# Bias adds and a reciprocal moved between engines in a three-part decoder of 14 layers

## Chip, cores and metric

One Trainium2 chip, eight NeuronCores. Each core works on one sequence of the batch of eight, with no traffic between cores. The time is the device time of the slowest core in microseconds (us). The comparison of kernels uses the median of several executions; the profile shows one execution, on the slowest core.

## What is computed

The input of a core is x, 128 tokens by 128 features, float32, and a context of the same size. Three residual parts follow one another:

```python
for i in range(8):                       # blocks, on _layernorm(x)
    Q = elu(x @ Wq + bq) + 1;  K = elu(x @ Wk + bk) + 1;  value = x @ Wv + bv
    KV = sum_s(K * value);  Ksum = sum_s(K)
    V = Q * KV / (Q * Ksum + 1e-6)
    x = ln(gelu_tanh(V @ Wo + bo) + x)
    x = ln(gelu_tanh(gelu_tanh(x @ W1 + b1) @ W2 + b2) + x)
# then one cross-attention with gates ("context"), not touched here
for i in range(6):                       # layers
    x = windowed_attention(shift_tokens(x)) + x          # 16 heads, window 32
    y = shift_tokens(x);  xn = (y - mean) / sqrt(var + 1e-5) * g + b
    a, gate = split(xn @ W1 + b1)                        # 2 x 341 features
    x = (a * gelu(gate)) @ W2 + b2 + x
```

## The kernel before

All five instruction streams (PE, ACT, DVE, POOL, SP) are written out by hand; each engine works through its own list in order, and semaphores tie them together. Tiles are 128 x 128: features on partitions and tokens along the free axis, except where a norm is taken, which needs tokens on partitions. There is no loop over tiles: one sequence is one tile, so almost everything is one serial chain from the first block to the last layer. All weights of blocks arrive early; a layer's weights come in double-buffered by SP.

**A block** (`attn_block`, twelve microseconds, eight times). PE has put the k and q biases into PSUM banks 0 and 1 ahead of time (`column_biases`: the identity as weights, and one column of biases broadcast over 128 tokens as the moving operand), then multiplies (L331). ACT takes the exponentials (L631), DVE forms K with its sum over tokens `ksum` (L840), Q (L845) and the sum `kvsum` (L849). The kernel writes Q/(Q*Ksum+eps) as (1/Ksum)*(1 - 1/(Q*Ksum/eps + 1)). For that ACT computes `kneg` = -ksum/eps (L633) and `den` = kneg*Q - 1 (L636), DVE takes `rden` = 1/den (L853), and POOL forms `wos`, Wo scaled by kvsum/ksum, by `kpos`, `kinv` (L1090, L1092) and L1097. PE adds a matmul of wos with ones (L342) and one with rden (L344) into bank 3, where a row bias stands already. ACT loads the gelu table (L637) meanwhile and then takes the gelu (L639). DVE adds the residual (L857), takes the norm (`layer_norm`: statistics L820, L822, centring L824, scaling L827), with the root by POOL's pow (L1077); PE transposes (L278) and DVE applies scale and bias (L833). Then the hidden layer: four matmuls (L354) into four banks, four gelus with a bias operand per partition (L644), four matmuls (L359), gelu (L647), and the second norm.

PE fills its waits with matmuls of zeros (`keep_clock`, L284), and in blocks 4 to 7 with products of weights for the later layers (`fold`, L318; ACT copies them out, L625) and fewer zeros.

**A layer** (27 us, six times) ends with the part that the change touches. The attention sum stands in bank 0. ACT copies its first 64 features to `xms` (L789) and DVE the other 64, shifted by a token (L1046), with a semaphore each, then DVE copies the whole to `xmid` (L1048). PE transposes xms (L585) and runs seven zero matmuls; DVE and POOL take the norm; PE transposes back (L278) and puts xmid into bank 0 (L595; in the last layer L592, and the row b2 by L593). Six matmuls (L600) give three gate chunks and then three chunks of a. ACT takes three gelus with bias operands (L793), DVE adds the bias of a and multiplies (L1055), PE multiplies by W2 (L607). ACT and DVE each add b2 while they copy the result to `xs` (L798, L1060), which starts the next layer (L448). ACT loads the gelu table right after xms (L790) and the exponential table after the gelus (L796).

Of the kernel before, what the change touches and what calls it, by code (L numbers as in the profile page):

```python
# [23 lines left out]
S, D = 128, 128  # L24
# [13 lines left out]
FILL_FOLD = 2  # L38
# [3 lines left out]
FILL_XMS, FILL_LN3, FILL_XNF, FILL_UU, FILL_XS, FILL_FIRST = 2, 7, 1, 1, 2, 1  # L42
# [23 lines left out]
HALF_BANKS = [3, 4]  # L66

# [24 lines left out]
KQ_BANKS = [1, 4]  # L92
X_BANK = 1
# [11 lines left out]
R_GATE, R_B2, R_END = RB * BLOCKS, RB * BLOCKS + 8, RB * BLOCKS + 8 + D  # L105
# [31 lines left out]
def program(nc, A):  # L137
    ctx = ExitStack()
    with ctx:
# [21 lines left out]
        ones_col = sb("ones_col", [128, 1])  # L161
# [19 lines left out]
        eluf, den, rden, junk, act1, yy = (sb(n, [128, S]) for n in ("eluf", "den", "rden", "junk", "act1", "yy"))  # L181
        wos = sb("wos", [128, D])
        kneg, kpos, kinv = (sb(n, [128, 1]) for n in ("kneg", "kpos", "kinv"))
# [88 lines left out]
        def _(pe):  # L272
# [25 lines left out]
            def row_bias(bank, at):  # L298

                pe.matmul(bank, ones_row[:, :], rows[:, at:at + D], start=True, stop=False)  # L300

            def fold(n, slot, fill):
# [19 lines left out]
                keep_clock(FILL_FOLD, 5)  # L322

            def attn_block(n):
# [10 lines left out]
                if n == 0:  # L335
                    pe.wait_ge(sem("rows0_in"), 16)
                    pe.wait_ge(sem("consts_made"), 2)
                row_bias(ps[3][:, 0:D], R_BLOCK + RB * n)
# [3 lines left out]
                pe.matmul(ps[3][:, 0:D], ones_col[:, 0:1].to_broadcast([128, S]), wos[:, :], start=False, stop=False)  # L342
# [6 lines left out]
                if n >= FOLD_FROM:  # L349
                    pe.wait_ge(sem("fold_sb"), 2 * (3 * (n - FOLD_FROM) + 2))  # L350
                if n == 0:
                    pe.wait_ge(sem("w1_in0"), 16)
                for c, b in enumerate((6, 7, 0, 1)):
                    pe.matmul(ps[b][:, 0:S], w[:, W_F1 + 128 * c:W_F1 + 128 * c + 128], x1[:, :],  # L354
                              start=True, stop=True).then_inc(sem("h_ps"), 1)
                pe.transpose(ps[4][:, 0:D], x1[:, :], ident[:, :]).then_inc(sem("res_ps"), 1)
# [35 lines left out]
            pe.wait_ge(sem("masks_made"), 7)  # L392
# [139 lines left out]

            def layer(l):
                w = w3[l % SLOTS]
                pe.wait_ge(sem("xs_lo"), l + 1)
                pe.wait_ge(sem("xs_hi"), l + 1)
# [46 lines left out]
                pe.wait_ge(sem("xms_hi"), l + 1)  # L583
                pe.wait_ge(sem("xms_lo"), l + 1)
                pe.transpose(ps[X_BANK][:, 0:D], xms[:, :], ident[:, :]).then_inc(sem("x_ps"), 1)  # L585
                keep_clock(FILL_LN3, 4)
# [30 lines left out]
        def _(act):  # L617
# [10 lines left out]
            def attn_block(n):  # L628
# [67 lines left out]
            act.activation(xs[0:64, :], ps[5][0:64, 0:S], ACT.Copy).then_inc(sem("xs_lo"), 1)  # L696
# [60 lines left out]
            def layer(l):  # L757
# [485 lines left out]
```

## Time and profile before

| what | value |
|---|---|
| median of 3 runs | 281.62 us (281.43 to 281.70) |
| the profiled execution | 281.7 us, span 279.8 us, core 7 the slowest |
| spans of the eight cores | 279.0 to 279.8 us |
| granted TensorE clock | 0.999 on core 0, 1.000 on the others |
| busy: PE, DVE, ACT, POOL | 255.4 (91%), 172.5 (62%), 179.0 (64%), 86.2 us (31%) |
| block 1 | 18.09 to 30.03 us |
| layer 2's norm and gated part | 190.2 to 196.5 us |
| DMA over the span | 83 GB/s of reads |

The span runs from the first to the last instruction; the profiled time is 1.9 us more than it. PE's 91% holds the zero matmuls, which fill waits, so it says little about what bounds the kernel. In the rows below a timeline line reads: start, length, engine, line, operation, output <- inputs, shapes, count, and in brackets how long the engine sat idle and what released it. Several records of one line that touch are merged, with their count.

### The profile page before, as it was taken

To read this page: it belongs to the slowest core of one execution; us is meant where nothing else is said; L and a number is where in the kernel's file an instruction comes from. 1 tells how busy PE (TensorE), PEld (TensorE's weight loads), DVE (VectorE), ACT (ScalarE), POOL (GpSimd) and SP (SyncE) were. 2 spreads that over 40 slices of the span, in tenths; PEclk is the share of its full clock that TensorE was granted. 3 is DMA by queue.
4 is the path that set the end of the run, shared out by engine and by line. 5 is a ranking of instruction groups with operands and counts; after the bars stand their busy time and mean duration, and the time that the engine had idled before them with its cause. 6 is when DMAs were issued, how large, how long until landed. Compare 5 with 4: busy or idle time off the path is not lost.

```text
span 279.8 us, 4756 instructions; the slowest of 8 cores (279.0 to 279.8 us)
## 1 busy us (share of the span) xinstructions
PE 255.4 (91%) x1639; PEld 168.2 (60%) x1639; DVE 172.5 (62%) x523; ACT 179.0 (64%) x522; POOL 86.2 (31%) x158
## 2 busy tenths in 40 slices
PE   7888878899889989899999999999999999999996
PEld 3456454676667766347655765586458545864684
DVE  3553535435353446789469937974896589549853
ACT  2453433567766753379478946895688578756971
POOL 2230313223131300273037204710561057006700
PEclk9999999999999999999999999999999999999999
DMA  4999995040444000000042005100700070000000
GB/s 82 289 327 332 258 318 208 2 131 27 145 157 146 0 2 0 0 4 1 0 139 91 0 2 173 56 2 1 217 13 0 0 229 2 0 4 1 0 2 9
DMA packets 4780, 23.60 MB, mean 84 GB/s; under 512 B 914, under 2 KB 1939, under 8 KB 3220
## 3 DMA queue, kind: packets, MB, share of 16 engines
q1 hardware_dynamic: 4756, 23.29, 26.5%
q8 instruction: 13, 0.21, 0.3%
q14 instruction: 11, 0.09, 0.1%
HBM read 23.23 MB, written 0.07 MB: 83 GB/s over the span
## 4 chain that ended last, share of the span: by engine, by line
PE 60%; DVE 19%; issue 7%; POOL 6%; ACT 6%; DMA 1%; SPq 1%; POOLq 0%; DVEq 0%
PE ps L473 8%; PE ps L501 6%; PE ps L529 5%; PE ps L463 5%; POOL ln_r L1077 4%; PE ps L284 4%; PE ps L600 3%; PE ps L354 3%; PE ps L479 3%; PE ps L278 3%; PE ps L359 3%; DVE stats L820 2%; DVE xn L827 2%; PE ps L514 2%; PE ps L607 2%
## 5 line engine op out<-in xcount | busy, mean ns | idle before, releaser
L284 PE MATMUL ps<-zeros_h 128*128 128x512 bf16 (+1 forms) x199 | 55.0, 388 | 1.0 <-DVE zeros_h L864 1.0
L1077 POOL TENSOR_TENSOR ln_r<-mv,minus_half 128x1 f32<-128x1 f32 x23 | 12.9, 562 | 94.5 <-DVE mv L822 94.5
L1135 POOL TENSOR_TENSOR wf<-wf 128x512 f32<-128x512 f32 (+1 forms) x30 | 31.7, 1055 | 3.4 <-DVE wf L969 2.6
L284 PEld LDWEIGHTS ps<-zeros_h 128*128 128x128 bf16 x199 | 18.7, 102 | 15.6 <-issue 2.4
L529 PE MATMUL ps<-pt,w 128*128 128x128 f32 x192 | 25.0, 278 | 0.0
L473 PE MATMUL ps<-wvo,xs 128*128 128x512 f32 x48 | 24.2, 606 | 0.0
L529 PEld LDWEIGHTS ps<-pt,w 128*128 128x128 f32 x192 | 22.8, 192 | 1.1 <-DVE pt L999 1.1
L960 DVE TENSOR_TENSOR wf<-ps,tabs 128x512 f32<-128x512 f32 x36 | 23.0, 679 | 0.0
L857 DVE TENSOR_TENSOR yy<-act,ps 128x128 f32<-128x128 f32 x16 | 4.6, 288 | 28.0 <-ACT act L647 20.9
L984 DVE TENSOR_REDUCE ps<-ps 128x2 f32<-128x256 f32 x48 | 18.3, 425 | 5.4 <-PE ps L501 5.4
L644 ACT ACTIVATE hh<-ps,par 128x128 f32<-128x128 f32 x32 | 9.1, 368 | 18.3 <-PE ps L354 18.3
L463 PE MATMUL ps<-w,xs 128*128 128x512 f32 x36 | 19.0, 610 | 1.5 <-DVE wf L969 1.5
L1130 POOL TENSOR_SCALAR ss<-ss 128x4 f32<-128x4 f32 (+1 forms) x24 | 5.6, 233 | 47.5 <-DVE ss L967 47.5
L720 ACT ACTIVATE w<-ps 128x512 f32<-128x512 f32 x24 | 14.4, 601 | 8.2 <-PE ps L473 8.2
L501 PEld LDWEIGHTS ps<-qkt 64*128 64x128 f32 x192 | 12.6, 186 | 11.0 <-ACT qkt L727 9.2
L501 PE MATMUL ps<-qkt 64*128 64x128 f32 x192 | 17.2, 297 | 1.3 <-ACT qkt L727 1.1
L1141 POOL TENSOR_TENSOR wf<-wf,inv 128x256 f32<-128x256 f32 x24 | 14.7, 612 | 10.5 <-ACT inv L716 10.5
L278 PE MATMUL ps<-ident,xn 128*128 128x128 f32 x25 | 8.3, 332 | 7.6 <-DVE xn L827 6.7
L479 PE MATMUL ps<-ident,wf 128*128 128x128 f32 x96 | 15.1, 279 | 0.0
L278 PEld LDWEIGHTS ps<-ident,xn 128*128 128x128 f32 x25 | 3.5, 140 | 19.1 <-DVE xn L827 19.0
L318 PE MATMUL ps<-wf 64*128 64x128 f32 x192 | 13.9, 285 | 0.0
L479 PEld LDWEIGHTS ps<-ident,wf 128*128 128x128 f32 x96 | 10.3, 140 | 5.2 <-POOL wf L1141 3.6
(204 smaller groups left out, 571.5 us busy)
## 6 DMA issues: line engine op xcount, KB each, us to landing
w<-in_w_dram SPq DMA_DIRECT2D x6, 1557.0 KB, 8.9
wf<-in_wf_dram SPq DMA_DIRECT2D x6, 1024.0 KB, 5.8
w<-in_w_dram SPq DMA_DIRECT2D x7, 768.0 KB, 14.8
w<-in_w_dram SPq DMA_DIRECT2D x1, 512.0 KB, 6.1
qks<-in_qk_scale_dram SPq DMA_DIRECT2D x1, 384.0 KB, 20.8
cst<-in_consts_dram SPq DMA_DIRECT2D x1, 320.0 KB, 8.1
w<-in_w_dram SPq DMA_DIRECT2D x2, 64.0 KB, 3.4
w<-in_w_dram SPq DMA_DIRECT2D x1, 128.0 KB, 3.8
```

What stands on the lines that cost most here:

```text
L278: pe.transpose(ps[5][:, 0:S], xn[:, :], ident[:, :]).then_inc(sem("xnt_ps"), 1)
L284: pe.matmul(ps[bank][:, 0:128 * parts].rearrange("p (h t) -> p h t", h=parts), zeros_h[:, :], zeros_h[:, :].unsqueeze(1).to_broadcast([128 ...
L463: pe.matmul(ps[(t + 1) % 2][:, :], xs[:, :], w3[l % SLOTS][:, W_QK + 512 * t:W_QK + 512 * t + 512], start=True, stop=True).then_inc(by("qk ...
L473: pe.matmul(ps[V_BANKS[t]][:, :], xs[:, :], wvo[:, l, 4 * t:4 * t + 4, :].rearrange("p h f -> p (h f)"), start=True, stop=True).then_inc(b ...
L479: m = pe.transpose(ps[2 + t % 2][:, 128 * i:128 * i + 128], a3[t][:, 2 * i:2 * i + 2, :].rearrange("p a e -> p (a e)"), ident[:, :])
L501: m = pe.matmul(ps[S_BANKS[t % 2][p]][:, S * j:S * j + S], qkt[t % 2][f, j, :], qkt[t % 2][f, 2 + j, :], start=False, stop=True, skip_grou ...
L529: m = pe.matmul(ps[0][:, 0:S], v3[:, 4 * t + h, :], pt3[t % 2][:, h, :], start=False, stop=(t == QUADS - 1 and h == 3))
L960: dve.tensor_tensor(dst[t][:, :, :].rearrange("p (c h) e -> p c h e", c=2), bank, tabs[:, l, i, :, :].unsqueeze(2).to_broadcast([128, 2, 4 ...
L984: st.mark(dve.tensor_reduce(mx[:, p, :], scores, AX.X, ALU.max))
L1077: pool.tensor_tensor(ln_r[:, :], mv[:, 1:2], minus_half[:, :], ALU.pow).then_inc(sem("ln_rstd"), 1)
L1135: pool.tensor_tensor(a, a, b[:, :, ::-1, :], ALU.add).then_inc(by("added", of), 1)
L1141: pool.tensor_tensor(a3[t][:, K_HEADS, :], a3[t][:, K_HEADS, :], inv3[t][:, K_HEADS].unsqueeze(2).to_broadcast([128, 4, DH]), ALU.mult)\
```

## The change

In blocks: the reciprocal is split by tokens. DVE computes den = ksum*Q + eps and its reciprocal for tokens 0 to 95; ACT computes the natural log and exp(-log) for tokens 96 to 127, ahead of its table load. `kpos` is computed by ACT instead of POOL. Signs and the factor eps are moved into constants and the gelu's scale. The four hidden biases are put into PSUM by PE (`hidden_biases`), so that the gelus carry no bias operand. The row bias b2 and the first two hidden biases now stand ahead of the norm's transpose, the other two behind it; the residual's transpose of x1 stands behind the second set of matmuls. Zero matmuls behind L344 go from 7 to 5 in blocks 0 to 3 and from 2 to 0 in blocks 4 to 7. In layers: the root goes from POOL to ACT (log, exp), ahead of its table load; three gate biases and two of the three a biases are put into PSUM by PE (`feed_biases`), and zero matmuls there go from 7 to 2; b2 is added in xmid's copy; the two halves of xs and of xms raise one semaphore.

```diff
+FILL_FOLD = 2, 0, 2
+FILL_LN1 = 5
-FILL_XMS, FILL_LN3, FILL_XNF, FILL_UU, FILL_XS, FILL_FIRST = 2, 7, 1, 1, 2, 1
+FILL_XMS, FILL_LN3, FILL_XNF, FILL_UU, FILL_XS, FILL_FIRST = 2, 2, 1, 1, 2, 1
...
+            def hidden_biases(n, pair):
+                if n >= FOLD_FROM:
+                    pe.wait_ge(sem("fold_sb"), 2 * (3 * (n - FOLD_FROM) + 1 + pair))
+                for c in (2 * pair, 2 * pair + 1):
+                    pe.matmul(ps[H_BANKS[c]][:, 0:S], ident[:, :], par1[:, n, P_F1 + c:P_F1 + c + 1].to_broadcast([128, S]),
+                              start=True, stop=False)
...
                 pe.wait_ge(sem("rden_ready"), n + 1)
+                pe.wait_ge(sem("rden_act"), n + 1)
...
-                fold(n, 1, FILL_LN)
+                fold(n, 1, FILL_LN1)
...
+                pe.wait_ge(sem("act_sb"), 2 * n + 1)
+                row_bias(ps[3][:, 0:D], R_BLOCK + RB * n + D, ones_row)
+                hidden_biases(n, 0)
                 turn_norm(ln_block(n, 0))
-                row_bias(ps[3][:, 0:D], R_BLOCK + RB * n + D)
+                hidden_biases(n, 1)
...
+            def feed_biases(l):
+                for col, b, (o, m) in zip((Q_BG, Q_BG + 1, Q_BG + 2, Q_BA, Q_BA + 1), G_BANKS + A_BANKS[0:2],
+                                          DI_CHUNKS + DI_CHUNKS[0:2]):
+                    pe.matmul(ps[b][0:m, 0:S], ident[:, 0:m], par3[:, l, col:col + 1].to_broadcast([128, S]),
+                              start=True, stop=False)
...
                 pe.transpose(ps[X_BANK][:, 0:D], xms[:, :], ident[:, :]).then_inc(sem("x_ps"), 1)
-                keep_clock(FILL_LN3, 4)
+                feed_biases(l)
+                keep_clock(FILL_LN3, 5)
...
-                    pe.matmul(ps[0][:, 0:D], ones_row[:, :], rows[:, R_B2:R_B2 + D], start=False, stop=False)
...
-                act.activation(kneg[:, :], ksum[:, :], ACT.Copy, scale=-1.0 / EPS_DEN).then_inc(sem("kneg_ready"), 1)
+                act.activation(kpos[:, :], ksum[:, :], ACT.Copy, bias=KSUM_MIN / EPS_DEN, scale=1.0 / EPS_DEN)\
+                    .then_inc(sem("kpos_ready"), 1)
                 act.wait_ge(sem("q_ready"), n + 1)
-                act.wait_ge(sem("kneg_ready"), n + 1)
-                act.activation(den[:, :], qf, ACT.Identity, bias=-1.0, scale=kneg[:, 0:1]).then_inc(sem("den_sb"), 1)
+                act.activation(lden[:, :], qf[:, RS:], ACT.Ln, bias=EPS_DEN, scale=ksum[:, 0:1]).then_inc(sem("lden_sb"), 1)
+                act.wait_ge(sem("lden_sb"), n + 1)
+                act.activation(rden[:, RS:], lden[:, :], ACT.Exp, scale=-1.0).then_inc(sem("rden_act"), 1)
                 act.preload_act_table_set(GELU_TANH_SET)
...
-                    act.activation(hh[:, c, :], ps[b][:, 0:S], ACT.Gelu_apprx_tanh,
-                                   bias=par1[:, n, P_F1 + c:P_F1 + c + 1]).then_inc(sem("h_sb"), 1)
+                    act.activation(hh[:, c, :], ps[b][:, 0:S], ACT.Gelu_apprx_tanh).then_inc(sem("h_sb"), 1)
...
+                norm_rstd(3 + l, ln_layer(l))
                 act.preload_act_table_set(GELU_SET)
...
-                dve.wait_ge(sem("den_sb"), n + 1)
-                dve.reciprocal(rden[:, :], den[:, :]).then_inc(sem("rden_ready"), 1)
+                dve.wait_ge(sem("q_ready"), n + 1)
+                st.mark(dve.tensor_scalar(den[:, :], qf[:, 0:RS], ksum[:, 0:1], EPS_DEN, ALU.mult, ALU.add))
+                st.settle()
+                dve.reciprocal(rden[:, 0:RS], den[:, :]).then_inc(sem("rden_ready"), 1)
...
-                dve.tensor_copy(xmid[:, :], ps[0][:, 0:S]).then_inc(sem("xmid_ready"), 1)
+                dve.tensor_scalar(xmid[:, :], ps[0][:, 0:S], p[:, Q_B2:Q_B2 + 1], None, ALU.add).then_inc(sem("xmid_ready"), 1)
...
+                    if c < 2:
+                        dve.tensor_tensor(uu3[0:m, c, :], ps[b][0:m, 0:S], gl3[0:m, c, :], ALU.mult)\
+                            .then_inc(sem("uu_ready"), 1)
...
-                    dve.tensor_scalar(xs[64:128, 1:S], ps[0][64:128, 0:S - 1], b2[64:128, :], None, ALU.add)\
-                        .then_inc(sem("xs_hi"), 1)
+                    dve.tensor_copy(xs[64:128, 1:S], ps[0][64:128, 0:S - 1])\
+                        .then_inc(sem("xs_ready"), 1)
...
-                pool.tensor_scalar(kpos[:, :], ksum[:, :], KSUM_MIN, None, ALU.max).then_inc(sem("kpos_ready"), 1)
...
-                norm_rstd(ln_layer(l))
```

## Rows read from the trace of the kernel before

**Rows 1.** The page, the chain of work that ended last, its shares by engine.

```profile
PE 60%; DVE 19%; issue 7%; POOL 6%; ACT 6%; DMA 1%; SPq 1%; POOLq 0%; DVEq 0%
```

**Rows 2.** Timeline of block 1, from Q to the output gelu.

```profile
19.41 0.29 DVE L845 SCALAR_TENSOR_TENSOR kqf<-eluf,ps 128x128 f32<-128x128 f32 x1
...
19.73 0.40 ACT L636 ACTIVATE den<-kqf,kneg 128x128 f32<-128x128 f32 x1 [0.27 <-DVE kqf L845]
19.88 0.08 DVE L849 DVE_READ_ACCUMULATOR junk<-ps,par,kqf 128x1 f32 x1
20.15 1.28 ACT L637 ACT_TABLE_LOAD   x1
20.16 0.95 DVE L853 RECIPROCAL rden<-den 128x128 f32<-128x128 f32 x1 [0.20 <-ACT den L636]
...
21.17 0.49 PE L344 MATMUL ps<-wos,rden 128*128 128x128 f32 x2
...
21.70 0.28 ACT L639 ACTIVATE act<-ps 128x128 f32<-128x128 f32 x1 [0.27 <-PE ps L344]
```

**Rows 3.** Instructions grouped by line and shape: count, busy us, mean ns.

```profile
L644 ACT ACTIVATE hh<-ps,par 128x128 f32<-128x128 f32 x32 | 9.1, 368 | 18.3 <-PE ps L354 18.3
...
L857 DVE TENSOR_TENSOR yy<-act,ps 128x128 f32<-128x128 f32 x16 | 4.6, 288 | 28.0 <-ACT act L647 20.9 <-ACT act L639 7.1
...
L1004 DVE RECIPROCAL ri<-rs 128x4 f32<-128x4 f32 x18 | 3.1, 171 | 0.1
```

**Rows 4.** Timeline of block 1, the hidden layer and the column biases.

```profile
24.79 1.16 PE L354 MATMUL ps<-x,w 128*128 128x128 f32 x8
25.32 1.14 ACT L644 ACTIVATE hh<-ps,par 128x128 f32<-128x128 f32 x4 [3.34 <-PE ps L354]
...
25.89 1.10 PE L359 MATMUL ps<-w,hh 128*128 128x128 f32 x8
...
26.83 0.61 PE L296 MATMUL ps<-bkq,ident 128*128 128x128 f32 x4
```

**Rows 5.** Timeline of block 6, the two output matmuls behind fold and fillers.

```profile
80.30 0.39 PE L342 MATMUL ps<-wos,ones_col 128*128 128x128 f32 x2
...
80.53 0.42 PE L344 MATMUL ps<-wos,rden 128*128 128x128 f32 x2
```

**Rows 6.** Timeline of layer 2, from xms to the next layer's xs.

```profile
190.25 0.29 DVE L1046 COPY xms<-ps 64x127 f32<-64x127 f32 x1 [2.41 <-PE ps L529]
...
190.63 0.14 PEld L585 LDWEIGHTS ps<-ident,xms 128*128 128x128 f32 x1 [0.48 <-DVE xms L1046]
...
190.80 1.67 PE L284 MATMUL ps<-zeros_h 128*128 128x512 bf16 x7
...
191.34 0.20 DVE L822 BATCH_NORM_AGGREGATE mv<-stats 128x2 f32<-128x9 f32 x1
...
192.21 0.29 DVE L827 TENSOR_SCALAR xn<-xc,ln_r 128x128 f32<-128x128 f32 x1 [0.29 <-POOL ln_r L1077]
...
192.92 0.41 DVE L833 TENSOR_SCALAR xnf<-ps,par 128x128 f32<-128x128 f32 x1 [0.42 <-PE ps L278]
...
193.91 0.87 ACT L793 ACTIVATE w<-ps,par 128x128 f32<-128x128 f32 x3 [2.10 <-PE ps L600]
194.66 0.86 DVE L1055 SCALAR_TENSOR_TENSOR w<-ps,par,w 128x128 f32<-128x128 f32 x3 [1.33 <-PE ps L600]
...
196.10 0.36 DVE L1060 TENSOR_SCALAR xs<-ps,par 64x127 f32<-64x127 f32 x1 [0.58 <-PE ps L607]
```

**Rows 7.** Timeline of the context's first norm, whose root ACT takes already.

```profile
102.08 0.20 DVE L822 BATCH_NORM_AGGREGATE mv<-stats 128x2 f32<-128x9 f32 x1
...
102.78 0.28 DVE L827 TENSOR_SCALAR xn<-xc,ln_r 128x128 f32<-128x128 f32 x1 [0.18 <-ACT ln_r L664]
```

**Rows 8.** Timeline of the last layer, around its b2 row.

```profile
274.16 0.41 DVE L833 TENSOR_SCALAR xnf<-ps,par 128x128 f32<-128x128 f32 x1 [0.42 <-PE ps L278]
...
275.34 0.87 ACT L793 ACTIVATE w<-ps,par 128x128 f32<-128x128 f32 x3 [2.29 <-PE ps L600]
```

More of the change, by code:

```diff
@@ L180, in program @@
         kf, qf = kqf[:, 0, :], kqf[:, 1, :]
-        eluf, den, rden, junk, act1, yy = (sb(n, [128, S]) for n in ("eluf", "den", "rden", "junk", "act1", "yy"))
+        eluf, rden, junk, act1, yy = (sb(n, [128, S]) for n in ("eluf", "rden", "junk", "act1", "yy"))
+        den, lden = sb("den", [128, RS]), sb("lden", [128, S - RS])
         wos = sb("wos", [128, D])
-        kneg, kpos, kinv = (sb(n, [128, 1]) for n in ("kneg", "kpos", "kinv"))
+        kpos, kinv = (sb(n, [128, 1]) for n in ("kpos", "kinv"))
         ksum, kvsum = sb("ksum", [128, 1]), sb("kvsum", [128, 1])
@@ L296, in column_biases, with row_bias @@
                     pe.matmul(ps[k][:, 0:S], ident[:, :], bkq[:, n, k:k + 1].to_broadcast([128, S]), start=True, stop=False)
-            def row_bias(bank, at):
-                pe.matmul(bank, ones_row[:, :], rows[:, at:at + D], start=True, stop=False)
+            def hidden_biases(n, pair):
[4 more added lines that the diff above has]
+                              start=True, stop=False)
+            def row_bias(bank, at, ones):
+                pe.matmul(bank, ones[:, :], rows[:, at:at + D], start=True, stop=False)
             def fold(n, slot, fill):
@@ L321, in fold @@
                 m.then_inc(sem("fold_ps"), 1)
-                keep_clock(FILL_FOLD, 5)
+                keep_clock(FILL_FOLD[slot], 5)
             def attn_block(n):
@@ L336, in attn_block @@
                     pe.wait_ge(sem("rows0_in"), 16)
[L337 to L338 removed]
+                    pe.wait_ge(sem("consts_made"), 3)
+                row_bias(ps[3][:, 0:D], R_BLOCK + RB * n, minus_row)
                 fold(n, 0, FILL_V if n else FILL_V0)
                 pe.wait_ge(sem("wos_ready"), n + 1)
[L342 removed]
+                pe.matmul(ps[3][:, 0:D], inv_eps[:, 0:1].to_broadcast([128, S]), wos[:, :], start=False, stop=False)
                 pe.wait_ge(sem("rden_ready"), n + 1)
+                pe.wait_ge(sem("rden_act"), n + 1)
                 pe.matmul(ps[3][:, 0:D], rden[:, :], wos[:, :], start=False, stop=True).then_inc(sem("o_ps"), 1)
[L345 removed]
+                fold(n, 1, FILL_LN1)
+                if n == 0:
+                    pe.wait_ge(sem("par_in"), 16)
+                pe.wait_ge(sem("act_sb"), 2 * n + 1)
+                row_bias(ps[3][:, 0:D], R_BLOCK + RB * n + D, ones_row)
+                hidden_biases(n, 0)
                 turn_norm(ln_block(n, 0))
[L347 removed]
+                hidden_biases(n, 1)
                 pe.wait_ge(sem("x1_ready"), n + 1)
[L349 to L350 removed]
                 if n == 0:
                     pe.wait_ge(sem("w1_in0"), 16)
[L353 removed]
+                for c, b in enumerate(H_BANKS):
                     pe.matmul(ps[b][:, 0:S], w[:, W_F1 + 128 * c:W_F1 + 128 * c + 128], x1[:, :],
[L355 to L356 removed]
+                              start=False, stop=True).then_inc(sem("h_ps"), 1)
                 for c in range(FC):
@@ L361, in attn_block @@
                 last.then_inc(sem("f_ps"), 1)
+                pe.transpose(ps[4][:, 0:D], x1[:, :], ident[:, :]).then_inc(sem("res_ps"), 1)
                 if n == 0:
@@ L695, in _ @@
             act.wait_ge(sem("xnt_ps"), LN_LOC + 1)
-            act.activation(xs[0:64, :], ps[5][0:64, 0:S], ACT.Copy).then_inc(sem("xs_lo"), 1)
+            act.activation(xs[0:64, :], ps[5][0:64, 0:S], ACT.Copy).then_inc(sem("xs_ready"), 1)
             def first_squares(l, bank, h, of):
@@ L788, in layer @@
                 act.wait_ge(*at("av_ps", "3b", l))
-                act.activation(xms[0:64, :], ps[0][0:64, 0:S], ACT.Copy).then_inc(sem("xms_lo"), 1)
+                act.activation(xms[0:64, :], ps[0][0:64, 0:S], ACT.Copy).then_inc(sem("xms_ready"), 1)
+                norm_rstd(3 + l, ln_layer(l))
                 act.preload_act_table_set(GELU_SET)
-                for c, ((o, m), b) in enumerate(zip(DI_CHUNKS, (2, 3, 4))):
+                for c, ((o, m), b) in enumerate(zip(DI_CHUNKS, G_BANKS)):
                     act.wait_ge(sem("g3_ps"), 3 * l + c + 1)
-                    act.activation(gl3[0:m, c, :], ps[b][0:m, 0:S], ACT.Gelu,
-                                   bias=par3[0:m, l, Q_BG + c:Q_BG + c + 1]).then_inc(sem("gl_sb"), 1)
+                    act.activation(gl3[0:m, c, :], ps[b][0:m, 0:S], ACT.Gelu).then_inc(sem("gl_sb"), 1)
                 if l < LAYERS - 1:
@@ L797, in layer @@
                     act.wait_ge(sem("f3_ps"), l + 1)
-                    act.activation(xs[0:64, :], ps[0][0:64, 0:S], ACT.Identity, bias=par3[0:64, l, Q_B2:Q_B2 + 1])\
-                        .then_inc(sem("xs_lo"), 1)
+                    act.activation(xs[0:64, :], ps[0][0:64, 0:S], ACT.Copy)\
+                        .then_inc(sem("xs_ready"), 1)
             act.wait_ge(sem("par3_in"), 16)
```

66 lines of the change are left out of this document (34 added, 32 removed).

## Prediction

> **What bounds the kernel now.** I read the chain of work that ended last first. No engine is full: the chain changes engine every few tenths of a microsecond, and PE holds most of it only because it stands in so many links [rows 1]. So this is a latency chain, and an edit is worth what it takes from a link on it. Then I read the timeline of one block of the first four, one of the last four, one layer and the last layer, since all others repeat them, and the groups by shape for prices. In each stretch the reader should look for what released the instruction that follows: that link counts, the rest is cover.
>
> **Part A, the split reciprocal (blocks).** Before, Q ends at 19.70, ACT's den runs to 20.13, DVE's reciprocal to 21.11, PE starts on it at 21.17, and its result is there at 21.66; the gelu starts at 21.70 [rows 2]. After, DVE must finish the accumulator read of kvsum (19.96) and forms den itself. I price that at 0.27: between 0.17, a guess for a very short instruction taken from the 171 ns of the smallest reciprocal, and the 288 ns of a full-width two-operand add [rows 3], near the upper end since 96 of 128 columns remain. Since the read overlaps its successor, den runs from 19.89 to 20.16 and the reciprocal starts about 20.19. The reciprocal costs 171 ns for 4 columns and 953 ns for 128 [rows 2, 3], so 6.3 ns a column, and 171 + 92 x 6.3 = 751 ns for 96. It ends at 20.94 where it ended at 21.11: 0.17 earlier, and PE's result would come at 21.49.
> But the gelu also needs its table. ACT now runs a log over 32 columns with a scale operand, an exp, and only then the load. The old den, 128 columns with a scale operand, took 0.40; a plain 128-column activation takes 0.28 [rows 2]. Taking 96 columns off the first at something under 1 ns each gives 0.32 (bounds 0.24 and 0.40); the exp I put at 0.22 (at most 0.28). So the load starts at 19.73 + 0.32 + 0.04 + 0.22 = 20.31 and ends 1.28 later, at 21.59 to 21.60, where it ended at 21.43 with 0.27 to spare [rows 2]. The gelu starts at 21.62, not at 21.53: the table load takes the place of the reciprocal as the last to arrive. Gain 0.08 a block; bounds 0 and 0.17. That holds for blocks 0 to 3.
> In blocks 4 to 7 PE comes to L342 only at 80.30, held by fold products and two zero matmuls that the change leaves there, and L344 follows 0.23 later [rows 5]; 0.21 is what two fp32 records need (below). Neither DVE nor ACT is last, and an earlier reciprocal brings 0 to 0.02. I take 0. Sum A: 4 x 0.08 = **0.32** (0 to 0.7).
> POOL's kpos goes to ACT into a slot where kneg stood. It feeds kinv and wos, which L342 needs, ahead of L344 in PE's list: cover, unless it came over 0.3 later; cost 0.
>
> **Part B, hidden gelus without bias operand.** L354's eight records take 1.16 us [rows 4] and L344's two 0.49 [rows 2], so one record passes every 0.11 us, and one fp32 matmul, which is two records, every 0.21 to 0.22. The gelus follow at 25.32, but with 368 ns each [rows 3] and 1.14 for four they come (1.14 - 0.368)/3 = 0.257 apart [rows 4]: ACT is slower than PE and its last one ends at 26.46, while PE's last product is there at 25.95. Without the operand a gelu takes 0.28 (L639 in rows 2) and its overlap leaves 0.19 or less between two, so PE sets the pace: the last one starts at 25.98 and ends at 26.26. L359's last matmul waits for just that, so the gain is 0.20 in all eight blocks: **1.60** (0.09 from the shorter last gelu alone, if the spacing stayed, so 0.7, to 0.22 each, so 1.8).
> What it adds: four column matmuls of PE. A column matmul costs as any other, four records in 0.61 with the tail [rows 4], so a pair occupies 0.43. The first pair and the row bias stand where two zero matmuls left, in the wait for the norm. The second pair stands behind the transpose: from the transpose to x1's matmuls DVE is 0.42 idle and then scales for 0.41 (as for xnf in rows 6), 0.88 with the hand-overs, and transpose and pair take 0.11 + 0.43 of it: about 0.3 to spare. In blocks 4 to 7 the first pair waits in addition for ACT's copies of the fold product, and behind that wait stands the norm's transpose, for which DVE waits. ACT takes these copies right behind the gelu, and I count them done before DVE has finished its statistics. Cost 0; without cover 0.2 to 0.4 in each of four blocks. The residual transpose, moved behind L359, is done before the second gelu ends: 0.
>
> **Part C, the root on ACT (layers).** With POOL's pow, xn starts 0.87 after the variance starts (191.34 to 192.21) [rows 6]. With ACT's log and exp in the context's norm it is 0.70 (102.08 to 102.78) [rows 7], by the same code. Gain 0.17 in six layers: **1.02** (0.9 to 1.1). Centring reads PSUM here and takes about 0.35; it ends before the exp does. The table load moves behind the exp: from 192.02 it ends at 193.30, and the first gelu is due at 193.91 - 0.17 = 193.74 [rows 6]: 0.44 of cover.
> On PE, five column matmuls and two zero ones take seven slots of 0.21, as the seven zero ones did; they are issued by 190.80 + 1.50 = 192.30, and xn ends at 192.33 now [rows 6]. Cost 0, but with 0.08 to spare where there was 0.25.
> Here the row and a rule part. In the rows a table load starts 0.02 after the activation ahead of it and costs 1.28 [rows 2]. The Trainium skill (ScalarE: Activation LUTs, What ACT_TABLE_LOAD costs) adds a drain of about 1380 ns to the 1283 ns of a load. The trace doesn't agree: the gelu at 21.70 runs 0.27 behind the load's end. By the page's figure both moved loads would become the bound.
>
> **Part D, the halves of xs and xms.** The b2 operand goes from the xs copies: 0.36 becomes 0.29, the time of the same shape without one [rows 6]. One wait for two halves instead of two saves something: PE started 0.09 behind the end of the xms copy (190.54 to 190.63) [rows 6], and I take 0.03 for xms and 0.02 for xs. xs: 5 x 0.09 = 0.45; xms: 7 x 0.03 = 0.21 with the first xs. Sum **0.66** (0.3 to 0.8). xmid gains an operand (0.36 for 0.29) and ends at 190.93, before the transposed xms is there at about 191.0: 0.
>
> **Part E, the products a x gelu.** Three in 0.86, paced by DVE: 0.34 each, 0.26 apart [rows 6]. Two of them become plain products of 0.29 (as 288 ns in rows 3), and PE's chunks come 0.21 apart, so the third ends 0.08 earlier (0.04 to 0.12): 6 x 0.08 = **0.48**.
>
> **Part F, the b2 row of the last layer.** From xnf to the first gelu it takes 1.18 there (274.16 to 275.34) [rows 8] and 0.99 in layer 2 (192.92 to 193.91) [rows 6]. The row's matmul held PE. Gain **0.19**.
>
> All six lie on the one chain and add: 0.32 + 1.60 + 1.02 + 0.66 + 0.48 + 0.19 = 4.27. Against the profiled execution, 281.7 - 4.27 = 277.4, span 275.5; the median stands 0.08 below that execution, so 277.35, or **277.4**. With every part at its lower end the gain is 3.0, at its upper end 5.0.
>
> **Rivals.**
> (1) The gelus and products lose little: an activation without a named operand may still read a constant operand. Against it: L639 has none and takes 0.28 beside 0.368. If B fell to nothing: 277.4 + 1.6 = **279.0**. Chance 0.10.
> (2) Column matmuls stand in the way of the norm's transpose in the layers. A matmul pair in which weights change each time could take 0.30 instead of 0.21, for which I take L354's first pair (0.49 with its tail in L344, rows 2) as a hint. Five give 1.5, with the fillers 1.93 behind 190.80, so 192.73 against 192.38: 0.35 in six layers, 277.4 + 2.1 = **279.5**. Chance 0.09.
> (3) The slower side: the column matmuls don't overlap at all, since all five take the same weights and a moving operand with step zero. Each then costs two full records, 0.55: the transpose comes 2.75 + 0.43 - 1.58 = 1.60 later in six layers, and x1's matmuls 0.4 later in eight blocks: 277.4 + 9.6 + 3.0 = **290.0**. It decides for slower from 0.37 a column matmul, where the six delays reach 4.27. Against it: L296 is such a matmul and two of them took 0.61 [rows 4]. Chance 0.02.
> (4) The clock falls, as 22 zero matmuls give way. None of the rows shows anything but a granted clock of 1.00. PE's 60% of the chain are 168 us [rows 1]; if a twentieth of that ran at 1.2 instead of 2.4 GHz it would cost 8.4 us: **285.8**. PE is as busy as before by my count. Chance 0.03.
> (5) A table load needs a second length of itself before the next activation. From rows: a load ending 1.28 later delays the gelu of a layer by 192.02 + 2.56 - 193.74 = 0.84 and that of a block by about 1.2: 277.4 + 5.0 + 9.8 = **292.2**. This is the Trainium skill's drain (same page and section). Against it stands the gelu 0.27 behind the load in rows 2. Chance 0.01.
> (6) The change doesn't do what it says for the time: each link that is cut has a second one right behind that I take for cover, and nothing is left: **281.6**. The spare times of 0.08 (transposes in layers) and 0.3 (x1) would have to be wrong everywhere. Chance 0.05, nearly all within 0.2%.
> (7) More than the sum, by shorter waits that I put at nothing: about **276.0**. Chance 0.06.
>
> **How the numbers follow.** The forecast has 0.64, with 276.6 to 278.6 as its own range. A range for 8 in 10 reaches from 276.1 to 279.6, with rivals 1 and 2 in it and most of (7). This kernel can be told from no change at about 0.2%, 0.56 us. Faster by more: 0.64 + 0.10 + 0.09 + 0.06 = 0.89; within: 0.04; slower: 0.02 + 0.03 + 0.01 + 0.01 = 0.07.
>
> **What would show it.** A: reciprocal 0.75, and in blocks 0 to 3 the table load ending at most 0.03 ahead of the gelu; wrong if the gelu is released by PE. B: four gelus in 0.92 instead of 1.14. C: variance to xn 0.70 in layers. D: xs 0.29. E: three products within 0.78. F: 0.99 in the last layer. Block length 11.94 would be 11.66, from block 4 on 11.64 for 11.84, a layer 26.99 less 0.37. Wrong altogether if the transpose of a norm is released by PE's own list instead of xn, or if the granted clock leaves 1.00.

## The result and the profile after

| | before | after |
|---|---|---|
| median, four runs each | 281.54 us | 277.12 us (276.67 to 277.44) |
| ratio | | 0.9839, 95% interval 0.9826 to 0.9851 |
| profiled execution, span | 281.7, 279.8 us | 276.67, 274.6 us |
| granted clock of the eight cores | 0.999 to 1.000 | 1.000 |
| busy: PE, DVE, ACT, POOL | 255.4, 172.5, 179.0, 86.2 us | 257.6, 171.7, 179.9, 80.6 us |

4.42 us were gained between the medians, 4.27 forecast. The sum is right to 0.2 us, its terms are not all: some were too small, one too large, and 0.26 us came from something that the prediction had not seen. Two executions of versions below (301.48 us of zero_gelu, 304.56 us of uu_zero) had four cores each at a granted clock of 0.82 to 0.90, and no number of this text uses them. Because the kernel is one chain, the length of a stage from one fixed matmul to the same one of the next round can be read to 0.02 us, and so each edit can be weighed by itself. The stages, each from the start of its first matmul in the timeline to that of the next one:

| stage | before | after | gain | forecast |
|---|---|---|---|---|
| block 1; blocks 2 and 3 | 11.94; 11.83 | 11.71; 11.61 | 0.23; 0.22 | 0.28 |
| blocks 4 to 7 | 11.84 | 11.64 | 0.20 | 0.20 |
| context | 14.15 | 14.14 | 0.01 | 0 |
| layer 0 | 27.37 | 26.91 | 0.46 | 0.37 |
| layers 1 to 3 | 26.99 | 26.55 | 0.44 | 0.37 |
| layer 4 | 27.25 | 26.55 | 0.70 | 0.37 |
| last layer, to the start of its last add (DVE L1065, after: L1098) | 26.73 | 26.20 | 0.53 | 0.47 |

Blocks 1 to 7 gave 1.47, the layers 3.01. Block 0 begins with waits for the first weights: in the profiled execution of after, block 1 starts at 17.35, in the profiles of the eleven changed versions below at 17.56 to 18.00 (17.8 on average), in two of the kernel before at 18.09 and 18.05. So this one execution was some 0.4 us lucky, and the fair gain there is about 0.3. In all, the stages gained 0.3 + 1.47 + 3.01 = 4.8 us, more than the medians did; the part on the prediction comes back to this.

The first output gelu of block 1, in the timeline of after (columns as before: start, length, engine, line). It answers to [rows 2].

```profile
17.35 0.71 PE L344 MATMUL ps<-xf,w 128*128 128x128 f32 x4 [0.50 <-DVE xf L859]
...
18.67 0.29 DVE L871 SCALAR_TENSOR_TENSOR kqf<-eluf,ps 128x128 f32<-128x128 f32 x1
...
19.00 0.32 ACT L661 ACTIVATE lden<-kqf,ksum 128x32 f32<-128x32 f32 x1 [0.28 <-DVE kqf L871]
...
19.14 0.27 DVE L879 TENSOR_SCALAR den<-kqf,ksum 128x96 f32<-128x96 f32 x1
19.35 0.23 ACT L663 ACTIVATE rden<-lden 128x32 f32<-128x32 f32 x1
19.45 0.75 DVE L881 RECIPROCAL rden<-den 128x96 f32<-128x96 f32 x1
...
19.59 1.28 ACT L664 ACT_TABLE_LOAD   x1
...
20.29 0.46 PE L358 MATMUL ps<-wos,rden 128*128 128x128 f32 x2
...
20.89 0.28 ACT L666 ACTIVATE act<-ps 128x128 f32<-128x128 f32 x1
```

Log 0.32, exp 0.23, den 0.27 and reciprocal 0.75 are as forecast. PE's product is there at 20.75, the table at 20.87, and the gelu starts at 20.89 with no wait named: the load is last. From the end of Q to the gelu it is 1.93 where it was 2.00 [rows 2].

The hidden layer of the same block, timeline of after, answering to [rows 4]:

```profile
23.98 1.16 PE L371 MATMUL ps<-x,w 128*128 128x128 f32 x8
24.50 0.95 ACT L671 ACTIVATE hh<-ps 128x128 f32<-128x128 f32 x4 [3.34 <-PE ps L371]
...
24.97 1.06 PE L375 MATMUL ps<-w,hh 128*128 128x128 f32 x8
...
26.07 0.28 ACT L673 ACTIVATE act<-ps 128x128 f32<-128x128 f32 x1 [0.62 <-PE ps L375]
```

The last gelu ends 1.47 after x1's first matmul (25.45 - 23.98), where it ended after 1.67: 0.20, as forecast. But the second output gelu starts 2.09 after it instead of 2.24: only 0.15. L375's eight records now take 1.06 with no room between them; PE goes from the first set straight into the second.

The end of a layer (layer 2), timeline of after, answering to [rows 6]:

```profile
187.18 0.29 DVE L1075 COPY xms<-ps 64x127 f32<-64x127 f32 x1 [2.41 <-PE ps L546]
...
187.52 0.14 PEld L610 LDWEIGHTS ps<-ident,xms 128*128 128x128 f32 x1 [0.45 <-DVE xms L1075]
...
187.69 1.28 PE L555 MATMUL ps<-par,ident 128*128 128x128 f32 x10
...
188.23 0.20 DVE L848 BATCH_NORM_AGGREGATE mv<-stats 128x2 f32<-128x9 f32 x1
...
188.91 1.28 ACT L817 ACT_TABLE_LOAD   x1
188.93 0.28 DVE L853 TENSOR_SCALAR xn<-xc,ln_r 128x128 f32<-128x128 f32 x1
...
189.64 0.41 DVE L859 TENSOR_SCALAR xnf<-ps,par 128x128 f32<-128x128 f32 x1 [0.43 <-PE ps L283]
...
190.63 0.71 ACT L820 ACTIVATE w<-ps 128x128 f32<-128x128 f32 x3 [0.43 <-PE ps L625]
191.29 0.52 DVE L1085 TENSOR_TENSOR w<-ps,w 128x128 f32<-128x128 f32 x2 [1.25 <-PE ps L625]
...
191.74 0.35 DVE L1088 SCALAR_TENSOR_TENSOR w<-ps,par,w 85x128 f32<-85x128 f32 x1
...
192.66 0.29 DVE L1093 COPY xs<-ps 64x127 f32<-64x127 f32 x1 [0.58 <-PE ps L632]
```

Variance to xn: 0.70 for 0.87. The load ends at 190.19 and the gelus start at 190.63, 0.44 of cover as forecast. From xnf to the first product it is 1.65, where [rows 6] have 1.74: a gain with no term in the prediction. The three products take 0.80 (191.29 to 192.09) for 0.86, and from the first product to xs it is 1.37 for 1.44.

The last layer, timeline of after, answering to [rows 8]:

```profile
269.28 0.41 DVE L859 TENSOR_SCALAR xnf<-ps,par 128x128 f32<-128x128 f32 x1 [0.42 <-PE ps L283]
...
270.27 0.71 ACT L820 ACTIVATE w<-ps 128x128 f32<-128x128 f32 x3 [0.43 <-PE ps L625]
```

From xnf to the first gelu it is 0.99 where it was 1.18.

### The profile page after: what moved, and what is told of

The parts are those of the page before. It is cut to its first block, busy times and chain, and to the rows that moved or that the text cites. A ratio compares the mean times of both kernels' runs of the same rounds, so it can differ in the third digit from the quotient of the medians.

```text
span 274.6 us, 4913 instructions; the slowest of 8 cores (273.9 to 274.6 us)
## 1 busy us (share of the span) xinstructions
PE 257.6 (94%) x1715; PEld 177.9 (65%) x1715; DVE 171.7 (63%) x532; ACT 179.9 (66%) x542; POOL 80.6 (29%) x143
## 4 chain that ended last, share of the span: by engine, by line
PE 65%; DVE 12%; DMA 8%; ACT 5%; SPq 3%; issue 3%; POOL 2%; DVEq 0%
DMA qks<-in_qk_scale_dram 8%; PE ps L490 8%; PE ps L546 6%; PE ps L518 6%; PE ps L289 5%; PE ps L480 5%; PE ps L496 4%; PE ps L625 3%; PE ps L331 3%; PE ps L371 3%; PE ps L555 2%; PE ps L531 2%; PE ps L283 2%; PE ps L375 2%; POOL ln_r L1110 2%
## 5 line engine op out<-in xcount | busy, mean ns | idle before, releaser
L289 PE MATMUL ps<-zeros_h 128*128 128x512 bf16 x153 | 44.3, 390 | 1.0 <-DVE zeros_h L892 1.0
L1110 POOL TENSOR_TENSOR ln_r<-mv,minus_half 128x1 f32<-128x1 f32 x17 | 9.5, 561 | 49.5 <-DVE mv L848 49.5
L289 PEld LDWEIGHTS ps<-zeros_h 128*128 128x128 bf16 x153 | 14.4, 102 | 10.5 <-issue 2.4
L671 ACT ACTIVATE hh<-ps 128x128 f32<-128x128 f32 x32 | 7.6, 278 | 18.3 <-PE ps L371 18.3
L650 ACT ACTIVATE wvo<-ps 128x512 f32<-128x512 f32 x24 | 12.6, 605 | 0.2
L331 PEld LDWEIGHTS ps<-wf 64*128 64x128 f32 x192 | 11.6, 187 | 1.5 <-issue 0.2
```

What stands on the lines that cost most here:

```text
L289: pe.matmul(ps[bank][:, 0:128 * parts].rearrange("p (h t) -> p h t", h=parts), zeros_h[:, :], zeros_h[:, :].unsqueeze(1).to_broadcast([128 ...
L331: m = pe.matmul(ps[FOLD_BANKS[slot][p]][:, D * j:D * j + D], wf[l % FOLD_SLOTS][f, F_V + at:F_V + at + D], wf[l % FOLD_SLOTS][f, F_O + at: ...
L1110: pool.tensor_tensor(ln_r[:, :], mv[:, 1:2], minus_half[:, :], ALU.pow).then_inc(sem("ln_rstd"), 1)
```

## The experiments

Unless said otherwise each is the changed kernel with one edit, and a comparison is with its stages: 11.61 for blocks 2 and 3, 11.64 for 4 to 7, 26.55 for layers 1 to 4. The runs were made on three chips, where the kernel before took 281.31, 281.56 and 282.23 us (the last two are medians of seven). So their times can't be set against 277.12 to a few tenths of a microsecond; the stages can, since those that an edit doesn't touch agree within 0.02 in all the profiles.

### What is last before the output gelu

```diff
-RS = 96
+RS = 64
```

> The changed kernel with the reciprocal split at token 64 instead of 96: DVE has 32 columns less, ScalarE 32 more. Theory (the table load is the last to arrive in blocks 0 to 3): DVE's reciprocal ends 0.2 us earlier, but the log and the exp are 0.03 longer each, so the load ends 0.05 later and the output gelu with it; blocks 1 to 3 take 11.66 to 11.76 us instead of 11.61 to 11.71, blocks 4 to 7 are the same 11.64 or 0.01 to 0.05 longer; in all 0.2 to 0.4 us slower. Rival (the reciprocal on DVE is still last): the gelu comes 0.1 to 0.2 earlier, blocks 1 to 3 at 11.45 to 11.5, in all 0.4 to 0.8 faster.

Measured: median 277.25, blocks 1 to 3 at 11.76, 11.66 and 11.67, blocks 4 to 7 at 11.66: longer by 0.05 and 0.02. Timeline of block 1:

```profile
19.86 0.55 DVE L881 RECIPROCAL rden<-den 128x64 f32<-128x64 f32 x1
...
20.07 1.28 ACT L664 ACT_TABLE_LOAD   x1
...
20.71 0.39 PE L358 MATMUL ps<-wos,rden 128*128 128x128 f32 x2
...
21.36 0.28 ACT L666 ACTIVATE act<-ps 128x128 f32<-128x128 f32 x1
```

The reciprocal is 0.20 shorter, and the gelu still starts 0.01 behind the load's end (21.35). The load is the bound; the rival falls. In blocks 4 to 7 it has become the bound too: in block 6 it ends at 79.77 and the gelu starts at 79.78.

```diff
-                act.activation(lden[:, :], qf[:, RS:], ACT.Ln, bias=EPS_DEN, scale=ksum[:, 0:1]).then_inc(sem("lden_sb"), 1)
...
-                act.activation(rden[:, RS:], lden[:, :], ACT.Exp, scale=-1.0).then_inc(sem("rden_act"), 1)
...
-                pe.wait_ge(sem("rden_act"), n + 1)
```

with RS = 128, so that DVE does it all:

> The changed kernel with the whole reciprocal on DVE (den too) and no log, exp or wait for them, so that ScalarE's table load starts 0.8 us earlier. Theory (in the changed kernel the load is last by 0.02 to 0.1, and the 96 columns stand just behind it): the reciprocal is 0.95 instead of 0.75 and becomes last, the gelu comes 0.10 later than in the changed kernel, blocks 1 to 3 at 11.71 to 11.81 for 11.61 to 11.71, blocks 4 to 7 up to 0.05 longer; in all 0.4 to 0.6 slower. Rival (the load is what limits and everything ahead of it counts): blocks get shorter, 0.3 or more faster in all.

Measured: median 277.82, blocks 2 and 3 at 11.72, 4 to 7 at 11.72 and 11.71: 0.11 and 0.07 longer. Timeline of block 1:

```profile
19.00 1.28 ACT L659 ACT_TABLE_LOAD   x1
...
19.73 0.95 DVE L876 RECIPROCAL rden<-den 128x128 f32<-128x128 f32 x1
...
20.74 0.49 PE L357 MATMUL ps<-wos,rden 128*128 128x128 f32 x2
...
21.27 0.28 ACT L661 ACTIVATE act<-ps 128x128 f32<-128x128 f32 x1 [0.98 <-PE ps L357]
```

The table is there at 20.28, and the gelu waits for PE. So the two bounds stand close: on one side of the split the reciprocal, on the other the load. Against this version the split by itself is worth about 0.1 a block. Moving den to DVE and starting the load early brings nothing alone: from Q's end (19.23) to the gelu it is 2.04, where the kernel before had 2.00. What blocks 2 and 3 still gain in this version, 0.11, is less than the 0.15 of the hidden layer (next part).

### The hidden layer

```diff
-                    act.activation(hh[:, c, :], ps[b][:, 0:S], ACT.Gelu_apprx_tanh).then_inc(sem("h_sb"), 1)
+                    act.activation(hh[:, c, :], ps[b][:, 0:S], ACT.Gelu_apprx_tanh, bias=scratch[:, 0:1]).then_inc(sem("h_sb"), 1)
```

> The changed kernel with a bias operand of zeros, one number for each partition, given back to the four hidden gelus; PE's work and the result are the same. Theory (the operand costs what the prediction said, but PE's back-to-back matmuls cap the gain at 0.15): gelus 0.368 instead of 0.278 us, four in 1.14 instead of 0.95, the second output gelu 0.15 later, all blocks 0.15 us longer, in all 1.2 us slower. Rival (the gain came from the order of PE's work, transposes and row bias): under 0.3 us slower.

Measured: median 278.39; blocks 0.16 longer (11.77; 11.80), 1.3 in all eight. Timeline of block 1:

```profile
24.56 1.16 PE L371 MATMUL ps<-x,w 128*128 128x128 f32 x8
25.08 1.15 ACT L671 ACTIVATE hh<-ps,scratch 128x128 f32<-128x128 f32 x4 [3.34 <-PE ps L371]
25.55 1.22 PE L375 MATMUL ps<-w,hh 128*128 128x128 f32 x8
26.81 0.28 ACT L673 ACTIVATE act<-ps 128x128 f32<-128x128 f32 x1 [0.58 <-PE ps L375]
```

A bias operand, even of zeros, makes a gelu longer (0.37 for 0.28), and L375 takes 1.22 for 1.06: PE waits between its records. Three quarters of a block's gain is this operand.

```diff
+                pe.transpose(ps[4][:, 0:D], x1[:, :], ident[:, :]).then_inc(sem("res_ps"), 1)
                 for c in range(FC):
                     pe.wait_ge(sem("h_sb"), FC * n + c + 1)
...
-                pe.transpose(ps[4][:, 0:D], x1[:, :], ident[:, :]).then_inc(sem("res_ps"), 1)
```

> The changed kernel with the transpose of x1 put back between the two sets of hidden matmuls. Theory (PE runs both sets without a gap now, so it is the bound there): one more record of 0.11 us stands in that run, every block is 0.10 to 0.11 longer, 0.8 to 0.9 in all. Rival (the last gelu is still the bound, as the prediction had it): 0 to 0.02 a block.

Measured: 278.08 in one execution; blocks 0.10 to 0.11 longer (11.71 and 11.72; 11.75). Timeline of block 1:

```profile
24.63 1.16 PE L371 MATMUL ps<-x,w 128*128 128x128 f32 x8
25.16 0.95 ACT L671 ACTIVATE hh<-ps 128x128 f32<-128x128 f32 x4 [3.34 <-PE ps L371]
25.63 0.27 PE L373 MATMUL ps<-ident,x 128*128 128x128 f32 x1
...
25.74 1.06 PE L376 MATMUL ps<-w,hh 128*128 128x128 f32 x8
26.83 0.28 ACT L673 ACTIVATE act<-ps 128x128 f32<-128x128 f32 x1 [0.72 <-PE ps L376]
```

The gelus are as short as in after, but one more record in the run of PE costs its full 0.11. With fast gelus PE's seventeen (here) or sixteen (after) records are the bound. The move of the transpose, which the prediction put at 0, is what keeps 0.11 of the gelus' gain: without it B would have given 0.05.

### The root

```diff
-                norm_rstd(3 + l, ln_layer(l))
...
                 normalise_p(l, 1)
+                norm_rstd(ln_layer(l))
```

(the first line in ScalarE's part, the second in GpSimd's; DVE's wait for the root goes back to the old semaphore with them)

> The changed kernel with the root of the layers' norms given back to GpSimd's pow, the table load again right behind xms; all else as changed. Theory: from the variance to xn 0.87 instead of 0.70 us, each of six layers 0.17 longer (26.72 for 26.55), 1.0 in all. Rival (other links of the layer gave the 0.44 a layer, and the root only moved the wait): under 0.05 a layer.

Measured: median 277.89; layers at 26.72, 0.17 longer each, blocks unchanged. Timeline of layer 2:

```profile
189.19 0.20 DVE L847 BATCH_NORM_AGGREGATE mv<-stats 128x2 f32<-128x9 f32 x1
189.46 0.57 POOL L1109 TENSOR_TENSOR ln_r<-mv,minus_half 128x1 f32<-128x1 f32 x1 [7.06 <-DVE mv L847]
190.06 0.29 DVE L852 TENSOR_SCALAR xn<-xc,ln_r 128x128 f32<-128x128 f32 x1 [0.29 <-POOL ln_r L1109]
```

0.87 from the variance to xn. Part C stands to the hundredth.

```diff
-FILL_XMS, FILL_LN3, FILL_XNF, FILL_UU, FILL_XS, FILL_FIRST = 2, 2, 1, 1, 2, 1
+FILL_XMS, FILL_LN3, FILL_XNF, FILL_UU, FILL_XS, FILL_FIRST = 2, 3, 1, 1, 2, 1
```

> The changed kernel with three zero matmuls instead of two behind the five column matmuls of a layer. Theory (the seven slots end 0.03 to 0.08 before xn is there, so an eighth stands in the way of the transpose): PE is free 0.21 later, the transpose comes 0.13 to 0.18 later in each layer, 26.68 to 26.73 for 26.55, 0.8 to 1.1 in all. Rival (there is more cover): 26.55.

Measured: 277.98 in one execution; layers 26.66 and 26.67, 0.11 to 0.12 longer. A slot of 0.21 costs 0.12, so about 0.10 of it was cover: PE's list was free a tenth of a microsecond before xn, close to the 0.08 of the prediction. The five column matmuls (L555: ten records in 1.28) cost no more than other matmuls, and nothing on the path.

### The products and the halves

```diff
-                    dve.wait_ge(sem("a3_ps"), 3 * l + c + 1)
                     dve.wait_ge(sem("gl_sb"), 3 * l + c + 1)
+                    dve.wait_ge(sem("a3_ps"), 3 * l + c + 1)
```

> The changed kernel with DVE's two waits ahead of each product a x gelu put back in the old order (gate first, then a). In the changed kernel the first product starts 1.65 us after xnf starts, before it was 1.74, and the prediction had no term for that. Theory W (the order of the two waits does it): 1.74 again, a layer 0.08 to 0.09 longer (26.63 for 26.55). Theory O (the operand of the old form does it, by being fetched before the start): 1.65 stays, a layer at 26.55.

Measured: 277.63 in one execution; layers 26.62 to 26.64, 0.08 longer. Timeline of layer 2:

```profile
190.29 0.41 DVE L859 TENSOR_SCALAR xnf<-ps,par 128x128 f32<-128x128 f32 x1 [0.43 <-PE ps L283]
...
192.01 0.52 DVE L1085 TENSOR_TENSOR w<-ps,w 128x128 f32<-128x128 f32 x2 [1.32 <-ACT w L820]
```

1.72 from xnf to the first product instead of 1.65. Theory W holds: the order of the two waits is worth 0.08. The bracket names ACT here, but the first gelu ends 0.45 before DVE starts (it began at 191.28 and takes 0.28), so PE's product of a is the one that comes last in both versions.

```diff
-                        dve.tensor_tensor(uu3[0:m, c, :], ps[b][0:m, 0:S], gl3[0:m, c, :], ALU.mult)\
+                        dve.scalar_tensor_tensor(out=uu3[0:m, c, :], in0=ps[b][0:m, 0:S], scalar=scratch[0:m, 0:1], in1=gl3[0:m, c, :], op0=ALU.add, op1=ALU.mult)\
```

> The changed kernel with the two plain products made into the old form again, with an operand of zeros for each partition; the order of waits stays the new one. Prediction's part E: the products are 0.34 instead of 0.29 and the third ends 0.08 later, a layer 0.08 longer (26.63). Theory O adds a later start of the first product, 1.74 for 1.65 after xnf, and makes it 0.14 to 0.17 a layer. Theory W has the start at 1.65.

Measured: 277.42 in the profiled execution; layers 26.63 and 26.64, 0.08 longer, with the first product in its new place (1.66 after xnf) and the first two taking 0.61 instead of 0.52. That is the price of the prediction's part E, though its sign (three products within 0.78) was missed by 0.02.

Both edits together:

> The changed kernel with both the old order of DVE's two waits ahead of the products and the operand of zeros in the first two. Each alone made a layer 0.08 longer. If they are two costs, in the start of the first and in the spacing of the three: 26.71. If they are two ways to be late for the same thing: 26.63.

Measured: 277.92 in one execution; layers 26.69 and 26.70, 0.15 longer. They are two costs, and nearly add.

```diff
-                pe.wait_ge(sem("xs_ready"), 2 * (l + 1))
+                pe.wait_ge(sem("xs_lo"), l + 1)
+                pe.wait_ge(sem("xs_hi"), l + 1)
```

and the same for xms, on ACT and DVE too:

> The changed kernel with a semaphore each for the two halves of xms and xs again, waited for in the old order; the copies stay without operand. Prediction: 0.03 for xms and 0.02 for xs, a layer 0.05 longer (26.60). What the other runs leave for it of the layer's 0.44: 0.44 - 0.17 (root) - 0.16 (products, order and operand, if they add) - 0.07 (operand of xs) = 0.04. Rival: nothing, 26.55.

Measured: 277.69 in one execution; layers 26.62, 0.07 longer. Timeline of layer 2:

```profile
187.82 0.29 DVE L1077 COPY xms<-ps 64x127 f32<-64x127 f32 x1 [2.41 <-PE ps L546]
...
188.21 0.14 PEld L612 LDWEIGHTS ps<-ident,xms 128*128 128x128 f32 x1 [0.49 <-DVE xms L1077]
```

0.39 from the copy's start to PE instead of 0.34. The prediction had 0.05 a layer for both.

### Layer 4 of the kernel before

The kernel before, with:

```diff
             dve.memset(ones_col[:, :], 1.0).then_inc(sem("scratch_made"), 1)
+            for i in range(9):
+                st.mark(dve.memset(xc[:, i:i + 1], 0.0))
```

> The kernel before with nine more tiny DVE instructions in the idle time at its start, so that DVE's list is longer by as many as the changed kernel's, and nothing else. In the kernel before, layer 4 alone took 27.25 instead of 26.99, on every core, with DVE idle 0.17 in front of its third product for no wait that the profile shows. Theory (DVE's own instruction stream comes in pieces, and a seam falls there): the seam moves to instructions nine places earlier in the code, layer 4 goes to 26.99, and another stretch may get up to 0.26 or hide it. Rival (something of that layer's data or transfers does it): layer 4 stays at 27.25.

Measured: layer 4 at 27.00, as layers 1 to 3, and blocks 1 to 7, the context and the last layer within 0.05 of what they were. The whole took 281.37 beside 281.31 of the kernel before, so the 0.25 does not show in the time; these are single executions, and seven of the kernel before on another chip went from 281.33 to 281.81. First the kernel before in layer 4, then this one:

```profile
249.41 0.35 DVE L1055 SCALAR_TENSOR_TENSOR w<-ps,par,w 85x128 f32<-85x128 f32 x1 [0.17 <-issue]
```

```profile
248.71 0.86 DVE L1057 SCALAR_TENSOR_TENSOR w<-ps,par,w 128x128 f32<-128x128 f32 x3 [1.32 <-PE ps L600]
```

The stall of 0.17 in front of the third product has gone, with nothing changed but the length of DVE's list ahead of it. It is the only idle time over 0.10 us on DVE in the kernel before for which the profile shows no wait, and neither this version nor the changed kernel has one. The changed kernel has nine more DVE instructions ahead of that place as well (eight den and a memset), so the 0.26 is put down to them and not to any priced edit. Theory holds as far as the place depends on the length of the list; that it is a seam in how the instruction stream is brought in isn't shown.

### A version from these readings

```diff
-RS = 96
+RS = 112
-FILL_FOLD = 2, 0, 2
+FILL_FOLD = 1, 0, 2
```

> The changed kernel with the split at token 112 and one zero matmul less between the fold and the output matmuls of blocks 4 to 7. Theory (table load last in blocks 0 to 3, PE's list in blocks 4 to 7, both by little): log and exp of 16 columns end 0.02 to 0.03 earlier and the load with them, while the reciprocal (0.85) ends 0.10 later and is just in time: blocks 1 to 3 shorter by 0 to 0.03; in blocks 4 to 7 PE comes 0.21 earlier, so that the load is last there too, 11.58 to 11.61 for 11.64. In all 0.1 to 0.3 faster than the changed kernel. Rival (the reciprocal of 112 columns is last already): blocks 1 to 3 0.02 to 0.06 longer, no gain in all.

Measured: median 276.99 (276.73 to 277.09), ratio to before 0.9839 (0.9823 to 0.9856); blocks 2 and 3 at 11.61 and 11.62, blocks 4 to 7 at 11.61. Timelines of block 1 and block 6:

```profile
19.78 1.28 ACT L664 ACT_TABLE_LOAD   x1
...
20.58 0.49 PE L358 MATMUL ps<-wos,rden 128*128 128x128 f32 x2
...
21.10 0.28 ACT L666 ACTIVATE act<-ps 128x128 f32<-128x128 f32 x1
```

```profile
78.74 0.49 PE L358 MATMUL ps<-wos,rden 128*128 128x128 f32 x2
...
79.27 0.28 ACT L666 ACTIVATE act<-ps 128x128 f32<-128x128 f32 x1
```

PE ends at 21.07 and the load at 21.06: the two are level at this split, and the gelu comes no sooner. Four blocks give 0.03 each. By the stages that is 0.1 us; the medians can't tell it from the changed kernel.

## Why the prediction was right, and where it was not

**The frame held.** It was read as a latency chain in which edits add, and the stages bear it out: each undone edit lengthened its own stages and left the others within 0.02. The prediction's own bounds were summed wrongly: its parts at their lower ends add to 2.3 and at their upper ends to 5.3, not to 3.0 and 5.0. A layer's 0.44 comes apart into root 0.17, order of waits and operand of the products 0.15, semaphores 0.07, and for the operand of the xs copies 0.05 is left, which no run tried alone (its rows say 0.07: 0.29 for 0.36).

**A, forecast 0.08 in blocks 0 to 3 and 0 in 4 to 7.** Measured 0.07: from Q to gelu 1.93 for 2.00. The named bound, the table load, was the right one (rs64, rs128). In blocks 4 to 7 some 0.04 is left after the gelus' 0.16 (in block 6, from Q to gelu 1.96 for 2.00), where the term said 0 to 0.02.

**B, forecast 0.20 a block: a step that failed.** The sentence "L359's last matmul waits for just that, so the gain is 0.20" took the last gelu as the bound on both sides of the edit. It ends 0.20 earlier, but PE became the bound first, and 0.15 to 0.16 came of it (zero_gelu). The four gelus take 0.95, not 0.92. The price of the moved transpose at 0 was right for where it went and missed what leaving its old place was worth: 0.11 a block (transpose_between). B was 1.2 to 1.3 instead of 1.60, the prediction's only large miss downwards.

**C, forecast 1.02.** 0.17 in each of six layers, with 0.44 of cover for the moved load, both as worked out. Outside the stages some of it is lost again, as said below.

**D, forecast 0.12 a layer.** About 0.12 to 0.14, of which the semaphores 0.07 and not 0.05.

**E, forecast 0.08 a layer.** The products' shape gave 0.08 as said. The change also swaps the two waits in front, which its description and the lines shown of its diff leave out, and the prediction has no term for it: another 0.07 to 0.08, so 0.15 a layer, 0.9 instead of 0.48.

**F, forecast 0.19.** From xnf to the first gelu 1.18 became 0.99, the 0.19 of the term. By difference it is 0.17: the last layer gained 0.53, less root, products and the xms part of the semaphores (0.17 + 0.15 + 0.04). No run undid this edit alone.

**The unseen 0.26** in layer 4 stood in the trace of before as a stage longer than its neighbours. Looking at one layer for all hid it.

**Why the total still came out.** The stages gained 4.8 for 4.27: A was 0.1 too small, E 0.4, the 0.26 was not foreseen, and B was 0.3 to 0.4 too large. The medians differ by 4.42 only, mainly because the time outside the longest span grew: it is 1.75 to 1.90 us in the executions of the kernel before and 2.07 to 2.25 in the four of the changed kernel. In the four of pool_root it is 1.82 to 1.85 again, so this loss of 0.2 to 0.3 goes with the root's move to ACT, and in the time part C is worth some 0.8 and not 1.02; how it comes about isn't shown. So the frame and most prices were right, but that the total is only 0.15 from the forecast is luck in part: misses of either sign and a loss that the prediction had no term for came close to cancelling.

**The rivals.** (1) falls: the gelu without operand is 0.278 us. (2) and (3) fall by L555's ten records in 1.28 and by fill3 (the sum of (3) has 3.0 for eight times 0.4, which is 3.2). (4): the granted clock stays at 1.00. (5) falls: the gelu at 20.89 starts 0.02 behind the load's end at 20.87. The Trainium skill (ScalarE: Activation LUTs, What ACT_TABLE_LOAD costs) adds a drain of about 1380 ns to a load; the trace does not agree, as no such time is paid here. (6) did not come. Of (7) a part did, in waits put at nothing: the order of two waits and the stall in layer 4.

## What to carry to other kernels

In a latency chain, price an edit by the next thing that arrives, and ask again for each engine after the edit: making four activations faster by 0.09 each moved the bound to PE's plain sequence of matmuls, and there a transpose standing in the middle cost its full 0.11. Compare every repeated stage with its neighbours before choosing one to stand for all, and read a diff for the order of waits as closely as for the operations. A split of work between two engines is tuned when both arrive together, and past that point it earns nothing.

## What the runs showed of the hardware that I had not expected

- Of two waits of DVE, putting the one that arrives last first made the instruction start 0.07 us earlier (1.65 against 1.72 from xnf; 0.08 a layer). Why is not shown.
- One semaphore raised by two engines, waited for once, instead of two waits: 0.07 us a layer at two places.
- A bias operand of zeros costs an activation the same as a real one: four gelus in 1.15 us, where a real one gives 1.14 and none 0.95.
- Nine tiny instructions more at the start of DVE's list, in idle time, took 0.25 us away from one layer 249 us later. Why is not shown.
- The time outside the span is 1.75 to 1.90 us in the kernels whose layers take their roots on POOL (before, before_nine, pool_root), and 1.91 to 2.25, on average 2.07, in those that take them on ACT. Why is not shown.
